# Attention probabilities of a Trainium2 block: the transposes move from TensorE to VectorE blocks and a pass through DRAM

## Chip, core and metric

One NeuronCore of a Trainium2 chip runs the whole program. The metric is the device time of one execution in microseconds, the median of several runs. Beside it stands one profiled execution, from whose trace all rows below are taken.

## What is computed

A transformer block on x of shape (8, 512, 256), all in float32: attention with 16 query heads in 4 groups of keys and values, then a mixture of 64 experts with 6 chosen per token by capacity 64, plus a shared gated MLP.

```python
x = x + layernorm(attn(layernorm(x)))
x = x + layernorm(ffn(layernorm(x)))

# attn, per batch; D = 128, 16 heads, 4 heads share k and v
q = xn @ wq + bq + pe;  k = xn @ wk + bk + pe;  v = xn @ wv + bv
scores = q @ k.T / sqrt(D), causal
probs = softmax(scores);  out = (probs @ v) reshaped @ wo
# ffn: softmax over 64 logits, top 6; each expert takes its first 64 tokens;
# y = sum_k w_k * expert_k(x) + shared(x)
```

## The kernel before

**Precision.** Float32 accuracy is kept by splitting each operand into a high and a low half of a shorter type. A product is then three matmuls, high x high, high x low and low x high (`mm3`, line 728). For every operand ScalarE rounds the high half (a copy into the shorter type) and another engine subtracts it to get the low one.

**Heads.** The attention part runs over N = 128 heads (8 batches of 16). For head n the queries stand in four blocks of 128 rows, and row block i needs only the first (i + 1) x 128 keys, so the scores of a head are 128 x 128, 256, 384 and 512. The steps of a head are:

- `make_q` (TensorE) with `position` (VectorE adds bias and position, ScalarE rounds q_h, GpSimd subtracts q_l).
- `scores(n, i)`: q against k into one PSUM bank. Block i = 0 takes a short cut: one matmul of 256 columns against k_h and k_l side by side, and one of 128; VectorE joins the two parts (`narrow_rest`, line 1549).
- `maxima(n, i)` (VectorE): causal mask and the row maximum, out of PSUM into the SBUF tile `prob`. Two heads have room there.
- `exponentials(n, i)` (ScalarE): exp with the row sum. `inverse(n, i)` (VectorE): 1/sum. `normalise(n, i)` (GpSimd): prob times the inverse.
- `turn(n, j)` (TensorE, line 805): for key block j the 128x128 blocks of `prob` of all rows i >= j are transposed into a PSUM bank, ten such blocks per head. `turned_high` (ScalarE) and `turned_low` (VectorE) take it out into `pt_h` and `pt_l`.
- `values(u, j)` (TensorE, line 816): v against the turned probabilities of a pair of heads. A unit u is one half of the query rows of a pair: the upper half has the four key blocks 3 to 0, the lower half two. They add up in `bank_o`; `output_high` (ScalarE) and `output_low` (VectorE) take it out, and `project_out(u)` multiplies it by wo into two banks that collect a whole batch.

**Order.** Nothing schedules: `even_step(m)` and `odd_step(m)` of each engine are lists written by hand, and semaphores join them. In step m TensorE makes the scores of head m, turns heads m - 1 and m - 2, multiplies values for unit m - 3 and projects unit m - 4. All products of scores, queries, keys and turns, and the work of the batch behind (router, shared MLP, masks; the table `BESIDE`), pass through a ring of five PSUM banks in the order of `RING_ORDER`. `QUIET` places the layer norms. `pick(b, r)` (VectorE) searches the first 64 tokens of each expert of batch b in eight rounds on 64 lanes. SP issues only the transfers of a batch in this part: x in, x and rows out. Behind the last head come the experts, whose weights SP loads as tiles come free.

## Time and profile before

| | us |
|---|---|
| runs before, median (lowest to highest) | 1376.52 (1375.96 to 1378.51) |
| the profiled execution, its span | 1375.5 |
| TensorE busy | 1303.9 (95%) |
| VectorE busy | 1097.9 (80%) |
| ScalarE busy | 855.8 (62%) |
| GpSimd busy | 796.4 (58%) |
| chain that ended last: TensorE, DMA | 87%, 4% |

A busy share is a mean over stages with different limits. The table of stretches tells more: it gives the busy time of each engine between two times of the span. The chain of waits is followed back from the last instruction. The times of starts show at what spacing TensorE works, since its matmuls overlap.

### The profile page before, as it was taken

Reading aid. Unit: us, or ns where it says so; the run is one execution under the profiler, and the core shown is the slowest. Engines: PE = TensorE matmul, PEld = TensorE weight load, DVE = VectorE, ACT = ScalarE, POOL = GpSimd, SP = SyncE. Lnnn points to the kernel's source line nnn. Section 1 sums busy time; section 2 is a strip of 40 time slices with the busy share of each in tenths; the row PEclk is TensorE's granted clock in tenths of the full one; section 3 lists DMA queues with packets and bytes.
Section 4 is the critical chain, followed back from the end, with each engine's and each line's share of the span. In section 5 each row is a group of like instructions: output and inputs, shape, how many; then the busy total and the mean of one; then the engine's idle time right before and its main releaser. Section 6 shows DMA issues by size and latency. Waiting matters only on the chain.

```text
span 1375.5 us, 26869 instructions
## 1 busy us (share of the span) xinstructions
PE 1303.9 (95%) x8614; PEld 1142.6 (83%) x8614; DVE 1097.9 (80%) x3647; ACT 855.8 (62%) x2322; POOL 796.4 (58%) x1058
## 2 busy tenths in 40 slices
PE   6999999999999999999999999999999999899860
PEld 5898999999999999999999999989999998855530
DVE  7778797889788987989788978898799889744436
ACT  6677666666666666666666666666666666644434
POOL 5666565557555655556555655565555654756646
PEclk9999999999999999999999999999999999999975
DMA  8200000100010001000100001000100015999969
GB/s 294 70 1 16 1 17 9 43 16 17 1 43 24 1 17 43 24 1 17 42 17 10 16 9 36 24 17 1 43 24 1 16 36 158 282 277 295 303 143 292
DMA packets 57402, 92.86 MB, mean 68 GB/s; under 512 B 5841, under 2 KB 38066, under 8 KB 57266
## 3 DMA queue, kind: packets, MB, share of 16 engines
q1 hardware_dynamic: 50114, 78.04, 17.9%
q0 software_dynamic: 7152, 13.11, 4.7%
q8 instruction: 72, 1.18, 0.4%
q14 instruction: 64, 0.52, 0.1%
HBM read 64.65 MB, written 26.49 MB: 66 GB/s over the span
## 4 chain that ended last, share of the span: by engine, by line
PE 87%; DMA 4%; POOL 2%; DVE 2%; issue 2%; ACT 1%; SPq 0%; DVEq 0%; POOLq 0%; ACTq 0%
PE bank_t L726 19%; PE bank_s L726 18%; PE bank_o L726 16%; PE bank_y L726 13%; PE bank_f L726 8%; PE bank_t L812 4%; PE bank_s L812 4%; PE bank_f L812 2%; DMA ffn_sums<-dsum,idx_s 2%; DMA fb<-ffn_sums 1%; POOL ffn_sums L2230 1%; POOL xg L2217 1%; DMA stage<-in_wq 0%; SPq L705 0%; DMA xg<-token_table,idx_g 0%
## 5 line engine op out<-in xcount | busy, mean ns | idle before, releaser
L2058 POOL TENSOR_TENSOR prob<-prob,rinv 128x512 f32<-128x512 f32 (+3 forms) x512 | 362.2, 725 | 250.2 <-DVE rinv L1573 249.7
L1169 ACT ACTIVATE prob<-prob,negmax 128x512 f32<-128x512 f32 (+3 forms) x512 | 283.2, 555 | 19.5 <-DVE negmax L1560 13.7
L2045 POOL TENSOR_TENSOR q_l<-q_sum,q_h 128x128 fp32r<-128x128 f32 x254 | 182.7, 740 | 107.7 <-ACT q_h L1149 104.9
L726 PE MATMUL bank_y<-wo_h,o_h 128*128 128x256 f32 x508 | 145.8, 287 | 0.6 <-DVE o_l L1587 0.6
L726 PE MATMUL bank_y<-wo_l,o_h 128*128 128x256 f32 x508 | 142.0, 280 | 0.0
L726 PE MATMUL bank_y<-wo_h,o_l 128*128 128x256 f32 x508 | 141.9, 279 | 0.0
L1182 ACT ACTIVATE pt_h<-bank_t 128x256 fp32r<-128x256 f32 (+3 forms) x208 | 89.7, 431 | 80.8 <-PE bank_t L812 73.4
L1182 ACT ACTIVATE pt_h<-bank_s 128x512 fp32r<-128x512 f32 (+3 forms) x203 | 88.0, 434 | 79.1 <-PE bank_s L812 73.8
L726 PE MATMUL bank_o<-pt_h,v_h 128*128 128x256 f32 x380 | 135.1, 356 | 0.7 <-DVE o_l L1587 0.7
L726 PE MATMUL bank_o<-pt_l,v_h 128*128 128x256 f32 x380 | 135.4, 356 | 0.0
L726 PE MATMUL bank_o<-pt_h,v_l 128*128 128x256 f32 x380 | 134.7, 355 | 0.0
L1194 ACT ACTIVATE o_h<-bank_o,bkv_s 128x512 fp32r<-128x512 f32 x127 | 87.0, 685 | 40.1 <-PE bank_y L726 21.4
L726 PE MATMUL bank_s<-k_both,q_h 128*128 128x256 f32 (+2 forms) x367 | 106.9, 361 | 3.0 <-DVE v_l L1546 1.6
L1579 DVE TENSOR_TENSOR pt_l<-bank_t,pt_h 128x256 fp32r<-128x256 f32 (+3 forms) x208 | 99.6, 480 | 8.4 <-ACT pt_h L1182 6.8
L1579 DVE TENSOR_TENSOR pt_l<-bank_s,pt_h 128x512 fp32r<-128x512 f32 (+3 forms) x203 | 97.6, 483 | 7.8 <-ACT pt_h L1182 6.3
L1566 DVE CUSTOM_DVE_ANT_0 prob<-bank_s,causal 128x512 f32<-128x512 f32 (+2 forms) x158 | 87.5, 554 | 18.7 <-PE bank_s L726 17.9
L726 PE MATMUL bank_t<-k_both,q_h 128*128 128x256 f32 (+2 forms) x343 | 99.0, 358 | 3.0 <-DVE negmax L1566 1.7
L726 PEld LDWEIGHTS bank_y<-wo_h,o_h 128*128 128x128 f32 x508 | 95.7, 188 | 6.4 <-DVE o_l L1587 0.8
L726 PEld LDWEIGHTS bank_y<-wo_l,o_h 128*128 128x128 f32 x508 | 95.7, 188 | 2.8
L1587 DVE SCALAR_TENSOR_TENSOR o_l<-bank_o,bkv_s,o_h 128x512 fp32r<-128x512 f32 x127 | 95.0, 748 | 3.2 <-ACT o_h L1194 3.2
L1169 ACT ACTIVATION_READ_ACCUMULATOR prob<-prob,negmax 128x1 f32 x512 | 97.1, 190 | 0.0
L726 PEld LDWEIGHTS bank_y<-wo_h,o_l 128*128 128x128 f32 x508 | 95.6, 188 | 0.0
(488 smaller groups left out, 4035.1 us busy)
## 6 DMA issues: line engine op xcount, KB each, us to landing
w_gu<-in_w_in SPq DMA_DIRECT2D x64, 352.0 KB
w_dn<-in_w_out SPq DMA_DIRECT2D x64, 160.0 KB
xio<-in_x SPq DMA_DIRECT2D x16, 512.0 KB, 4.7
token_table<-rows SPq DMA_DIRECT2D x8, 640.0 KB, 3.7
ffn_sums<-keys SPq DMA_DIRECT2D x4, 1024.0 KB
ffn_sums<-ytr SPq DMA_DIRECT2D x16, 256.0 KB, 2.2
fa<-ffn_sums SPq DMA_DIRECT2D x8, 512.0 KB, 7.5
fb<-ffn_sums SPq DMA_DIRECT2D x8, 512.0 KB, 8.2
```

The lines of the kernel that those rows point to most:

```text
L726: return pe.matmul(o, l, r, start=start, stop=stop, skip_group_check=True)
L812: last = pe.transpose(bk[:, (i - j) * P:(i - j + 1) * P], prob[:, r, tri[i] + j * P:tri[i] + (j + 1) * P], ident[:])
L1169: act.activation(p_, p_, ACT.Exp, bias=negmax[:, r, i:i + 1], scale=-1.0, accum_out=rsum[:, r, i:i + 1]).then_inc(exp_made, 1)
L1182: act.activation(pt_of(pt_h, n, j), bk[:, 0:(TT - j) * P], ACT.Copy).then_inc(pt_high, 1)
L1194: act.activation(out_tiles(u)[0], out_bank(u)[:], ACT.Identity, bias=bkv_s[:, 2 * g + 1:2 * g + 2]).then_inc(o_high, 1)
L1566: dve.tensor_tensor_reduce(out=prob[:, r, tri[i]:tri[i + 1]], in0=bk[:, 0:w], in1=causal[:, T - w:T], scale=-1.0, scalar=BIG, op0=ALU.add, ...
L1579: dve.tensor_tensor(l_, bk[:, 0:(TT - j) * P], plain(h_), ALU.subtract).then_inc(taken, 1)
L1587: dve.scalar_tensor_tensor(out=low[:, cols], in0=out_bank(u)[:, cols], scalar=bkv_s[:, 2 * g + 1:2 * g + 2], in1=plain(high[:, cols]), op0 ...
L2045: pool.tensor_tensor(l_[:, cols], sum_of(step)[:, cols], plain(h_)[:, cols], ALU.subtract).then_inc(pos_low, 1)
L2058: pool.tensor_tensor(p_, p_, rinv[:, r, i:i + 1].to_broadcast([P, (i + 1) * P]), ALU.mult).then_inc(prob_made, 1)
L2217: pool.indirect_dma_start(xg[j % NX][:], None, table, bass.IndirectOffsetOnAxis(idx_g[:, j:j + 1].bitcast(U32), 0)).then_inc(dma_g[j % NX] ...
L2230: pool.indirect_dma_start(sums, bass.IndirectOffsetOnAxis(idx_s[:, j:j + 1].bitcast(U32), 0), dsum[j % ND][:], None, compute_op=ALU.add).t ...
```

## The change

The ten transposes of a head leave TensorE for all but the last two heads. In their place:

- `blocks(n, i)`: VectorE transposes `prob` in blocks of 32 x 32 into a tile `raw`, so that each 32x32 block is turned in its place.
- SP stores `raw` to an internal DRAM tensor `turned` (`store_moved`, `store_moved_pair`: four transfers each, one per group of 32 partitions) and loads it back with the blocks in their turned places into `pt_l` (`load_moved`), one load per half of a pair.
- `pieces_high` (ScalarE) rounds `pt_l` into `pt_h`; `pieces_low` (GpSimd) subtracts in place.
- `values` reads the new layout, where the columns of a row block are four runs of 32, and takes one row block of 128 rows per head at a time.
- ScalarE normalises row blocks 3 and 2, GpSimd 1 and 0. VectorE takes two inverses at once (`inverses`). Block i = 0 of the scores loses its short cut.
- Every engine has one `step(m)` in a new order: values of unit m - 5, projection of unit m - 6. SP's transfers of a batch are placed at numbered steps between those of the turning.
- `pick` works on the experts of two batches at once, on 128 lanes.

```diff
-        RING_ORDER = (
-            (("b", 3, 1), ("t", 1, 2), ("t", 0, 2), ("s", 3, 0), ("t", 3, 1), ("b", 0, 0), ("b", 1, 0),
...
+        RING_ORDER = (("b", 0, 2), ("b", 2, 1), ("s", 1, 1), ("v", 0, 5), ("s", 0, 1), ("s", 2, 0), ("b", 3, 1),
+                      ("b", 1, 1), ("s", 3, 0))
...
+            def store_moved(n):
+
+                r, pair = n % 2, n // 2
+                if pair > 1 and not r:
+                    sp.wait_ge(dma_turned[1], 16 * (pair - 1))
+                sp.wait_ge(blocks_made[3], n + 1)
+                sp.wait_ge(blocks_made[2], n + 1)
+                for a in range(NQD):
+                    sp.dma_start(moved[1][pair % 2, a, :, :, r, :].rearrange("b j w -> j b w"),
+                                 raw[1][a * QD:(a + 1) * QD, :, 0, :]).then_inc(dma_raw[1], 16)
...
+            def load_moved(pair, half):
+                sp.wait_ge(dma_raw[half], 16 * NQD * (2 * pair + 2 if half else pair + 1))
+                if pair:
+                    sp.wait_ge(values_in, products(2 * pair - 1 - half, 0))
+                sp.dma_start(plain(pt_l[half][:]).rearrange("p a r w -> p a (r w)"),
+                             moved[half][pair % 2].rearrange("a b j r w -> (b j) a (r w)")
+                             ).then_inc(dma_turned[half], 16)
...
+                if m % 2:
+                    if by_dma(m - 1):
+                        store_moved(m - 1)
+                    if by_dma(m - 2):
+                        load_moved((m - 2) // 2, 0)
+                    if by_dma(m):
+                        store_moved(m)
+                    if by_dma(m - 1):
+                        load_moved((m - 1) // 2, 1)
+                    if by_dma(m):
+                        store_moved_pair(m // 2)
...
-                if i == 0:
-
-                    mm(bk[:, 0:2 * P].rearrange("p (s k) -> p s k", s=2), q_h[:, r, 0:P], k_both[:, :, g % 2, 0:P],
-                       start=True)
-                    mm(bk[:, 0:P], q_l[:, r, 0:P], k_h[:, g % 2, 0:P], stop=True).then_inc(full, 1)
-                    return
...
+            def pieces_high(u):
+                half = half_of(u)
+                act.wait_ge(dma_turned[half], 16 * (u // 2 + 1))
+                for w in pieces_of(half):
+                    act.activation(pt_h[half][:, :, :, w], plain(pt_l[half][:, :, :, w]), ACT.Copy
+                                   ).then_inc(turned_high_made, 1)
...
+            def blocks(n, i):
+
+                r, half = n % 2, i // 2
+                if half and n:
+                    dve.wait_ge(dma_raw[1], 16 * NQD * n)
+                if not half and n > 1 and not r:
+                    dve.wait_ge(dma_raw[0], 16 * NQD * (n // 2))
+                dve.wait_ge(prob_made[i], n + 1)
+                o_ = raw[half][:, :, 0 if half else r, :].rearrange("p b (s c) -> p s b c", c=QD)
+                dve.transpose(o_[:, slot_of(i, 0)::-2] if i else o_[:, 1:2],
+                              prob[:, r, tri[i]:tri[i + 1]].rearrange("p (j b c) -> p j b c", b=NQD, c=QD)
+                              ).then_inc(blocks_made[i], 1)
...
+            def pieces_low(u):
+                half = half_of(u)
+                for k, w in enumerate(pieces_of(half)):
+                    low = pt_l[half][:, :, :, w]
+                    pool.wait_ge(turned_high_made, piece_count(u // 2, half, k))
+                    pool.tensor_tensor(low, plain(low), plain(pt_h[half][:, :, :, w]), ALU.subtract
+                                       ).then_inc(turned_low_made, 1)
```

The order of the instructions shows the move at three places. On TensorE before, in the middle of the attention part, between the queries of one head and the values of a unit (`bank_s`, `bank_t`, `bank_f` are banks of the ring, `ident,prob` is a transpose):

```order
L812 MATMUL bank_t<-ident,prob 128x128 x3
L812 MATMUL bank_s<-ident,prob 128x128 x4
L726 MATMUL bank_t<-k_both,q_h 128x512 x2
L726 MATMUL bank_t<-k_both,q_l 128x512
L726 MATMUL bank_o<-pt_h,v_h 128x2x128
L726 MATMUL bank_o<-pt_l,v_h 128x2x128
L726 MATMUL bank_o<-pt_h,v_l 128x2x128
```

On TensorE after, behind the last value products of a unit:

```order
L801 MATMUL bank_o<-pt_h_82,v_h 128x2x128
L801 MATMUL bank_o<-pt_l_84,v_h 128x2x128
L801 MATMUL bank_o<-pt_h_82,v_l 128x2x128
L801 MATMUL bank_f<-k_both,q_h 128x128 x2
L801 MATMUL bank_f<-k_both,q_l 128x128
L801 MATMUL bank_s<-k_both,q_h 128x384 x2
L801 MATMUL bank_s<-k_both,q_l 128x384
```

The transposes are gone, the values come in pieces of two times 128 columns throughout, and the i = 0 scores are three matmuls of 128 columns. On VectorE before, around the narrow block of scores (`ISA` is the maximum, `negmax` its accumulator):

```order
L1587 SCALAR_TENSOR_TENSOR o_l<-bank_o,bkv_s,o_h 128x512
L1553 TENSOR_TENSOR prob<-bank_s,causal 128x128
L1573 RECIPROCAL rinv<-rsum 128x1
L1579 TENSOR_TENSOR pt_l<-bank_t,pt_h 128x256
L1560 ISA prob,negmax<-bank_s,prob 128x128
L1560 ISA negmax 128x1
L1573 RECIPROCAL rinv<-rsum 128x1 x2
L1579 TENSOR_TENSOR pt_l<-bank_f,pt_h 128x384
```

On VectorE after, around the same block of a later step (`raw_80` holds row blocks 3 and 2, `raw_79` blocks 1 and 0):

```order
L1599 STREAM_TRANSPOSE raw_80<-prob 128x4x4x32
L1599 STREAM_TRANSPOSE raw_80<-prob 128x3x4x32
L1637 TENSOR_TENSOR x_l<-bank_s,x_h 128x512
L1588 RECIPROCAL rinv<-rsum 128x2
L1580 ISA prob,negmax<-bank_t,causal 128x256
L1580 ISA negmax 128x1
L1580 ISA prob,negmax<-bank_f,causal 128x128
L1588 RECIPROCAL rinv<-rsum 128x2
L1617 SCALAR_TENSOR_TENSOR o_l<-bank_o,bkv_s,o_h 128x512
L1599 STREAM_TRANSPOSE raw_79<-prob 128x2x4x32
```

The subtractions out of PSUM became block transposes from SBUF, and the inverses came together. On SP before, one batch of the attention part:

```order
L638 DMA xio<-in_x 128x4x256
L622 DMA out<-xio 128x4x256
L627 DMA ffn_sums<-ytr 128x2x256
L632 DMA token_table<-rows 128x4x320
L650 DMA xio<-in_x 128x4x256
```

On SP after, one pair of heads within a batch (`pt_l_84` and `pt_l_83` are the tiles of the upper and the lower half):

```order
L647 DMA out<-xio 128x4x256
L667 DMA turned<-raw_80 32x4x224 x4
L684 DMA pt_l_83<-turned 128x4x192
L667 DMA turned<-raw_80 32x4x224 x4
L684 DMA pt_l_84<-turned 128x4x448
L676 DMA turned<-raw_79 32x4x192 x4
L696 DMA xio<-in_x 128x4x256
```

Fourteen transfers of a pair stand between two transfers of the batch.

## Rows read from the trace of the kernel before

**Rows 1.** Stretches: start:end length, busy of PE, PEld, DVE, ACT, POOL, clock, DMA share, GB/s.

```profile
30.00:37.00 7.00, 4.39 (x15) 3.37 (x16) 6.90 (x20) 3.73 (x10) 7.00 (x7) 0.76 0.95 336
...
523.20:669.90 146.70, 146.70 (x987) 133.95 (x986) 125.95 (x417) 95.16 (x259) 83.47 (x118) 1.00 0.06 20
...
1160.00:1170.00 10.00, 9.42 (x67) 8.52 (x67) 8.01 (x19) 3.21 (x6) 0.10 (x1) 1.00 0.46 121
```

**Rows 2.** Timeline of TensorE in a steady stretch: start us, us, engine, line, instruction.

```profile
602.59 0.28 PE L726 MATMUL bank_s<-k_both,q_h 128*128 128x256 f32 x1
602.71 0.23 PE L726 MATMUL bank_s<-k_both,q_l 128*128 128x128 f32 x1
602.77 0.45 PE L726 MATMUL bank_t<-xn_h,wq_h 128*128 128x512 f32 x1
...
611.25 0.60 PE L812 MATMUL bank_s<-ident,prob 128*128 128x128 f32 x4
611.60 0.71 PE L726 MATMUL bank_t<-k_both,q_h 128*128 128x512 f32 x2
612.15 0.39 PE L726 MATMUL bank_t<-k_both,q_l 128*128 128x512 f32 x1
612.38 0.28 PE L726 MATMUL bank_y<-wo_h,o_h 128*128 128x256 f32 x1
```

**Rows 3.** The chain of waits by line, and one group of the transposes.

```profile
by line: PE bank_t L726 19.5%; PE bank_s L726 18.5%; PE bank_o L726 16.0%; PE bank_y L726 13.1%; PE bank_f L726 8.2%; PE bank_t L812 4.1%; PE bank_s L812 4.0%; PE bank_f L812 2.0%; issue 1.8%; DMA ffn_sums<-dsum,idx_s 1.6%; DMA fb<-ffn_sums
...
L812 PE MATMUL bank_t<-ident,prob 128*128 128x128 f32 x515 | 90.4, 273 | 0.0
```

**Rows 4.** Timeline of TensorE in a router step.

```profile
1110.61 0.31 PE L726 MATMUL bank_s<-gw,x_h 128*128 128x128 f32 x1
1110.75 0.24 PE L726 MATMUL bank_s<-gw,x_l 128*128 128x64 f32 x1
```

**Rows 5.** Groups of VectorE: count, busy us, mean ns, idle before.

```profile
L1573 DVE RECIPROCAL rinv<-rsum 128x1 f32<-128x1 f32 x512 | 72.6, 152 | 17.6 <-ACT prob L1169 17.2
L1659 DVE MAX8 first<-keys 64x8 f32<-64x576 f32 x56 | 41.3, 738 | 0.0
L1579 DVE TENSOR_TENSOR pt_l<-bank_t,pt_h 128x512 fp32r<-128x512 f32 x53 | 36.3, 685 | 0.0
L1579 DVE TENSOR_TENSOR pt_l<-bank_t,pt_h 128x128 fp32r<-128x128 f32 x54 | 15.5, 287 | 1.7 <-ACT pt_h L1182 1.3
```

**Rows 6.** Groups of ScalarE, the last with four shapes in one mean.

```profile
L1169 ACT ACTIVATE prob<-prob,negmax 128x512 f32<-128x512 f32 x128 | 91.5, 715 | 3.7 <-DVE negmax L1566 3.2
L1169 ACT ACTIVATE prob<-prob,negmax 128x384 f32<-128x384 f32 x128 | 78.0, 610 | 1.1 <-DVE negmax L1566 0.9
...
L1182 ACT ACTIVATE pt_h<-bank_t 128x256 fp32r<-128x256 f32 (+3 forms) x208 | 89.7, 431 | 80.8 <-PE bank_t L812 73.4
```

**Rows 7.** Groups of GpSimd.

```profile
L2058 POOL TENSOR_TENSOR prob<-prob,rinv 128x512 f32<-128x512 f32 x128 | 133.2, 1041 | 224.6 <-DVE rinv L1573 224.4
L2045 POOL TENSOR_TENSOR q_l<-q_sum,q_h 128x384 fp32r<-128x384 f32 x127 | 129.4, 1019 | 0.0
L2058 POOL TENSOR_TENSOR prob<-prob,rinv 128x384 f32<-128x384 f32 x128 | 107.2, 838 | 8.7 <-DVE rinv L1573 8.6
L2045 POOL TENSOR_TENSOR q_l<-q_sum,q_h 128x128 fp32r<-128x128 f32 x127 | 58.7, 462 | 107.7 <-ACT q_h L1149 104.9
```

**Rows 8.** DMA issues (count, KB each, us to landing), and two issues on SP's timeline.

```profile
xio<-in_x SPq DMA_DIRECT2D x16, 512.0 KB, 4.7
token_table<-rows SPq DMA_DIRECT2D x8, 640.0 KB, 3.7
fb<-ffn_sums SPq DMA_DIRECT2D x8, 512.0 KB, 8.2
out<-xio SPq DMA_DIRECT2D x7, 512.0 KB, 2.9
...
1117.85 0.44 SPq L667 DMA_DIRECT2D xio<-in_x  x1
```

More of the change, by code:

```diff
@@ L264, in build @@
         dma_f = [sem(f"dma_f{b}") for b in range(NB)]
[L265 removed]
+        dma_onto = sem("dma_onto")
         zero_made = sem("zero_made")
@@ L616, in sync_program @@
             sp.dma_start(table[NT:NT + 1, :], zero_f[0:1, 0:ROW]).then_inc(dma_zero, 16)
-            for n in range(6, len(pieces)):
-                load_piece(n)
             def store_x2(b):
@@ L751, in make_k @@
                     pe.wait_ge(taken, u)
+                if b and g == 0:
+                    for c in range(EC):
+                        _, _, split_, u = use("tx", b, c)
+                        pe.wait_ge(split_, u + 1)
                 project(bk, wkv_h, wkv_l, 2 * g * P).then_inc(full, 1)
@@ L819, in values @@
                 g, half = h // QPG, half_of(u)
-                for r in range(2):
-                    _, _, low, use_ = use("t", n + r, j)
-                    pe.wait_ge(low, use_ + 1)
+                if by_pe(n):
+                    for r in range(2):
+                        _, _, low, use_ = use("t", n + r, j)
+                        pe.wait_ge(low, use_ + 1)
+                else:
+                    pe.wait_ge(turned_low_made, piece_count(n // 2, half, 0 if j > 1 else 1))
                 if j == UNIT_KEYS[half][0]:
@@ L1335, in odd_step @@
[L1335 to L1341 removed]
+            for m in range(N + 5):
+                step(m)
             def gate_out(step):
@@ L1850, in half @@
+                quiet_step(m, 1)
+                taken_out(m - 1, 0)
+                quiet_step(m - 7, 0)
+            for m in range(N + 8):
+                step(m)
             def half(k):
```

533 lines of the change are left out of this document (222 added, 311 removed), and 13 rows, old and new, of tables (BESIDE, RING_ORDER).

## The prediction

> **What bounds the kernel now.** I read the stretches first [rows 1]. From about 45 us on one batch of 16 heads takes 146.7 us, and in the stretch shown TensorE is busy for all of it at a granted clock of 1.00, while VectorE is busy 125.95, ScalarE 95.16 and GpSimd 83.47 us; the transfers fill 6% of the DMA engines. Five more stretches of 146.7 us read alike. Next the chain of waits [rows 3]: its attention part is TensorE's matmuls on line 726 and its transposes on line 812, one behind another, with hardly a wait. So here TensorE's own time sets the end, and an instruction taken from it is worth what it spaces the next one by. That I read from starts in a steady stretch [rows 2], since matmuls overlap and their means mislead: 512 columns space 0.23 us (612.15 to 612.38), 256 columns 0.12 (602.59 to 602.71), 128 columns 0.06 (602.71 to 602.77). Four transposes space 0.35 (611.25 to 611.60), and the pair of 512 columns behind them takes 0.55 where two alone take 0.46, so four cost 0.44, or 0.11 each. The chain agrees: 4.1, 4.0 and 2.0% of 1375.5 us are 139 us on 1280 transposes, 0.1085 each.
>
> **The change, part by part.** *TensorE, taken away.* Heads 0 to 125 lose their ten transposes: 126 x 10 x 0.1085 = **-136.7 us**, all of it on the path. The last two heads keep theirs.
>
> *TensorE, dearer.* The scores of the first query block (i = 0) go back from a matmul of 256 columns and one of 128, spaced 0.18 in all [rows 2], to three of 128, each with a weight load of its own. Three times 0.06 would be 0.18 again; but where the router changes weights at every short matmul, one of 128 columns spaces the next by 0.14 [rows 4]. Three cost between 0.18 and 0.42 us; I take 0.33, which is the 0.11 of the transposes, also 128 columns with new weights each. That is 0.15 on 128 heads, **+19 us** (0 to +31). The products with the values are cut from 512 columns into two of 256: 2 x 0.12 against 0.23, **+1 us**. Their moving operand now comes in runs of 32 elements; no row shows such a view, so a slowdown there is open, and I take none, since the first i = 0 matmul, which reads its 256 columns as two runs of 128, kept the full spacing of 0.12 [rows 2].
>
> So one batch on TensorE becomes 146.7 - 160 x 0.1085 + 16 x 0.15 = **131.8 us**, 8.2 a head, if nothing else is slower.
>
> *VectorE.* It loses the low halves out of PSUM (four a head, 0.685 us at 512 down to 0.287 at 128 columns, 1.94 a head), two of four inverses (0.152 each), the extra addition for the narrow block (taken as one 128-column operation, 0.287), and, on average over two batches, half of some 15 picks of 0.74 [rows 5]: 16 x (1.94 + 0.30 + 0.29) + 5.5 = 46 us a batch. It gains four block transposes a head, of 512 to 128 elements. No row shows one; the nearest are the same four sizes in one pass, 1.94 us a head, slope (0.685 - 0.287) / 384 = 1.04 ns an element. With that price VectorE ends at 126 - 46 + 31 = **111 us** a batch, under TensorE's 132. At two passes an element, the other end, it is 1.33 us a head more, 132 us: level with TensorE. I take one pass. The Trainium skill (VectorE: DVE Perf Modes, The three transpose paths) gives 311 ns for a 128x128 block transpose of 16-bit data; ten such pieces would be 3.1 us a head and VectorE at 130 us a batch, an estimate from that figure alone.
>
> *ScalarE.* Gone are four high halves a head, 0.431 us in the mean. New are the normalisations of blocks 3 and 2, priced as exponentials of the same shape, 0.715 + 0.610, and per pair three copies of 768, 768 and 1024 elements: at 0.82 ns an element beyond 512 these are 0.925, 0.925 and 1.135, 1.49 a head [rows 6]. 95.2 + 16 x (1.325 + 1.49 - 1.724) = **113 us**. *GpSimd* loses those two normalisations (1.041 + 0.838) and gains the subtraction of the low pieces: q_l shows 0.462 for 128 and 1.019 for 384, so 1.86 for 768 and 2.41 for 1024, 6.1 a pair [rows 7]. 83.5 + 16 x (3.06 - 1.88) = **102 us**. All three stay below 132, but each at 77 to 86%, where only VectorE was before, at 86%, with TensorE never waiting for it.
>
> *DRAM.* Per pair of heads SP now issues 12 stores (two times 448 KB, once 384 KB) and 2 loads (896 and 384 KB): 14 issues at some 0.4 us, 6 of 16.5 us, cover enough. Rows: a store of 512 KB lands in 2.9 us, one of 640 KB in runs of 1.25 KB in 3.7, a load of 512 KB in 4.7 [rows 8]. What counts is the one loop that closes over it: ScalarE's two copies for a pair (2.06), then in its order the normalisation of block 3 (0.72), the exponential of block 0 (0.40 by that slope) and the normalisation of block 2 (0.61), VectorE's transpose of block 2 (0.55), the stores (three issues of 0.4, then 2.9) and the load (4.7 plus 384 KB at the 336 GB/s of [rows 1], 5.9), which releases the copies of the next pair. Sum 14.3 us a pair against TensorE's 16.5: covered, with 2 us to spare. The stores move 1.25 MB and the loads as much, 2.6 MB in 16.5 us, half of those 336 GB/s.
>
> *SP's queue.* SP waits in order, so the row and x transfers of a batch now stand among the turning's DMAs; each was put some steps behind its producer. If one waits, the stores behind it wait, then the load, then ScalarE's copies.
>
> *Filling and emptying.* Values follow their scores by five heads, not three. The work of two more heads moves from the start to the end. At the start VectorE, not TensorE, is full (6.90 of 7.00 us, TensorE 4.39 at a mean clock of 0.76 [rows 1]), so there TensorE idles more; at the end the last pair must pass DRAM and then the last two heads through PSUM. Of the last 10 us before the experts TensorE idled 0.6. I estimate five more steps at the start with some 1.3 us idle each, and as much at the end: **+12 us** (0 to +25). The expert part is untouched.
>
> **Sum.** It is made on the profiled execution, 1375.5 us of span; the median of the runs is 1376.5, 1 us above it. 1375.5 - 136.7 + 19 + 1 + 12 = 1271. For in-order engines at 85% I add 0.6 us a batch, +5 (0 to +25): 1276, and 1277 on the scale of the median.
>
> **Rivals.** (a) *VectorE takes over.* The block transposes run at two passes, or its waits between them add up: 132 us busy a batch plus the 4 to 8 us that it cannot help waiting for scores, 136 to 140, 4 to 8 over TensorE's. Eight batches: 1308 to 1340. For it: nothing in the rows prices this instruction. Against: the shapes are plain.
>
> (b) *The loop through DRAM takes over, and the kernel is slower.* Its price is the latency of two transfers. Where the DMA engines are full, 512 KB took 8.2 us [rows 8]; a store at 8.2 + 1.2 and a load at 8.2 + 1.2 make the loop 4.3 + 18.8 = 23.1 us a pair, 6.6 over TensorE, on 63 pairs 416 us: 1690. It decides from 16.5 us a pair; from 18.1 (100 us lost on 63 pairs) the gain is gone, and at 20 the time is some 1500. For it: single-buffered landing tiles, stores that must land before the load starts. Against: the engines would be half full, not full.
>
> (c) *A transfer that permutes is far slower than one that copies.* If these count as such, (b) happens at once and many times over: at 19 times 2.9 and 5.9 us a pair takes 170 us, the kernel over 10,000. The Trainium skill (VectorE: DVE Perf Modes, The three transpose paths) warns that a plain copy transposing by strides is 19 times slower than the crossbar's when the innermost destination stride is large. Against: every run here is contiguous, 768 to 1792 bytes, and the store of 1.25 KB runs landed in 3.7 us [rows 8].
>
> (d) *It costs less than I book.* Three short score matmuls at 0.18, no stalls, filling for nothing: 1376.5 - 136.7 + 1 = 1241, up to 1255.
>
> (e) *The gain is given back by small waits* of every engine on the others, some 13 us a batch: no change.
>
> **How the numbers follow.** Forecast (TensorE still the bound, 1255 to 1305): 0.54. (a) to 1350: 0.21. (b): 0.13. (c): 0.01. (d): 0.07. (e): 0.04. The likeliest gives 1277. The range takes the forecast, (a) and the upper part of (d), 1246 to 1350; (b), (c), (e) and the rest of (d), 0.2 together, stay out. Within 0.2% of 1376.5 (2.8 us), which is what a measurement of this kernel can tell from no change, I put 0.04; faster 0.82, slower 0.14.
>
> **What would show it.** Right: a batch of 130 to 135 us with TensorE busy in nearly all of it; the i = 0 scores spaced about 0.33; the block transpose of 512 elements at 0.65 to 0.75 us; the stores landing in 2 to 3 us, the large load in 5 to 6; ScalarE's copies not waiting for the DMA. (a) shows as TensorE waiting for scores banks or VectorE's outputs, with transposes above 1 us; (b) as ScalarE's copies waiting on the DMA tile in every pair; SP's order as waits of several us in SP's queue just ahead of a store. The +12 for filling is wrong if the time between the last q and the first expert weights behind it grows by over 20 us.

## The result: 0.8% faster, not 7%

| | us, median | ratio to before, 95% interval |
|---|---|---|
| before, in the same rounds | 1378.51 | |
| after | 1370.03 | 0.9925 (0.9905 to 0.9945) |
| forecast | 1277 (1246 to 1350) | 0.93 |

One of the seven runs after took 3015.8 us and counts in no ratio; the ratios are estimated from the other runs, so they are not exactly the quotients of the medians. The sign was right and the size was not: 8.5 us came of the 99.5 that were forecast, and the time lies outside the range. The profiled execution after has a span of 1369.2 us. Its page begins and chains like this (busy time by engine; then the chain that ended last, by engine and by line):

```profile
PE 1222.8 (89%) x8250; PEld 1090.0 (80%) x8250; DVE 1020.6 (75%) x3198; ACT 949.8 (69%) x2267; POOL 940.5 (69%) x991
...
PE 49%; DVE 17%; DMA 11%; POOL 7%; issue 6%; SPq 4%; ACT 4%; DVEq 0%; POOLq 0%; ACTq 0%
PE bank_t L801 13%; PE bank_s L801 12%; PE bank_o L801 10%; PE bank_y L801 8%; PE bank_f L801 5%; DMA turned<-raw 4%; POOL pt_l L2056 2%; DMA ffn_sums<-dsum,idx_s 2%; DVE prob L1580 2%; DVE raw L1599 2%; DMA xio<-in_x 2%; SPq L676 2%; DVE stat L1504 2%; DMA pt_l<-turned 2%; DMA fb<-ffn_sums 1%
```

No engine has become the bound: TensorE's busy time fell by 81 us, and the span by 6. In the chain TensorE holds half where it held 87%, and the rest is spread over every other engine and the DMA. To see the loss in one place, cut the span at VectorE's low half of an output (one a head): the first, the 17th and the 113th stand at 59.3, 184.4 and 1041.0 us, the last at 1150.2. So the second row holds six batches (columns as in [rows 1]):

```profile
0.00:59.30 59.30, 43.71 (x199) 36.64 (x200) 38.66 (x110) 36.74 (x81) 28.54 (x38) 0.90 0.84 268
184.40:1041.00 856.60, 811.17 (x5624) 758.40 (x5623) 689.28 (x2136) 644.03 (x1507) 615.29 (x655) 0.99 0.58 168
...
1041.00:1150.20 109.20, 94.30 (x620) 84.91 (x618) 84.58 (x260) 75.95 (x183) 70.63 (x72) 0.95 0.66 194
1150.20:1369.20 219.00, 153.87 (x1007) 100.00 (x1007) 114.44 (x410) 93.05 (x264) 126.56 (x123) 0.87 0.92 256
```

The same cuts of the kernel before stand at 49.2, 180.0, 1060.7 and 1165.9. So the start cost 4.4 us more, six batches took 856.6 instead of 880.7, 24 less where 86 were forecast, and from there to the end it took 328.2 instead of 314.8. A batch is 142.8 us, against 146.7 [rows 1] and a forecast of 132.4. TensorE stands still for 856.6 - 811.2 = 45.4 us of the six, where before it never did. What it waits for there (us in total, times, longest):

```profile
PEld bank_y L801 <- DVE o_l L1617: 36.7, 18, 4.0
PE bank_y L801 <- DVE o_l L1617: 31.6, 15, 3.9
DVE stat L1504 <- DMA xio<-in_x: 21.3, 6, 4.5
DVE raw L1599 <- DMA turned<-raw: 19.6, 25, 2.4
ACT pt_h L1230 <- DMA pt_l<-turned: 17.2, 16, 2.7
...
PE bank_s L801 <- POOL k_both L2035: 5.0, 3, 2.1
```

About 32 us are the output projection waiting for the low half of the output (the PEld row, its weight loads, shows the same waits), 10 the first scores of a batch waiting for the keys (k_both, three banks together: 5.0, 3.5 and 1.8). The other rows are waits one step further back: VectorE for the load of x, VectorE's block transposes for the stores to DRAM, ScalarE's copies for the loads from DRAM. They are the suspects.

The first suspect has its whole story in four rows of one timeline (start us, us; waited time and releaser in brackets): SyncE issues a pair's four stores, then the load of x; it lands after 4.5 us; VectorE has stood before the statistics for 3.4; the output's low half comes behind them, and TensorE has waited 2.8.

```profile
649.51 1.77 SPq L676 DMA_DIRECT2D turned<-raw  x4
651.38 0.40 SPq L696 DMA_DIRECT2D xio<-in_x  x1
...
655.93 1.40 DVE L1504 BATCH_NORM_STATS2 stat<-xio 128x6 f32<-128x256 f32 x4 [3.43 <-DMA xio<-in_x]
657.92 0.73 DVE L1617 SCALAR_TENSOR_TENSOR o_l<-bank_o,bkv_s,o_h 128x512 fp32r<-128x512 f32 x1
...
658.71 0.58 PE L801 MATMUL bank_y<-wo_h,o_h 128*128 128x256 f32 x1 [2.77 <-DVE o_l L1617]
659.09 0.41 PE L801 MATMUL bank_y<-wo_l,o_h 128*128 128x256 f32 x1
659.30 0.41 PE L801 MATMUL bank_y<-wo_h,o_l 128*128 128x256 f32 x1
```

The last rows also show what a wait costs beyond itself: behind it 256 columns are spaced 0.21 us (659.09 to 659.30), where at the full 2.4 GHz it is 0.12 [rows 2]: TensorE, having stood still, comes back at the lower of its two levels, 1.2 GHz (granted clock 0.50 from 659 to 661). The 5 us from 660 on read a mean granted clock of 0.83. What the granted clock falls short of full adds up to 12.0 us over the six batches, where it was nothing in the kernel before.

### The profile page after: what moved, and what is told of

Read it like the earlier page. It is cut to its first block, busy times and chain, and to the rows that moved or that the text cites. A ratio compares the mean times of both kernels' runs of the same rounds, so it can differ in the third digit from the quotient of the medians.

```text
span 1369.2 us, 27054 instructions
## 1 busy us (share of the span) xinstructions
PE 1222.8 (89%) x8250; PEld 1090.0 (80%) x8250; DVE 1020.6 (75%) x3198; ACT 949.8 (69%) x2267; POOL 940.5 (69%) x991
## 4 chain that ended last, share of the span: by engine, by line
PE 49%; DVE 17%; DMA 11%; POOL 7%; issue 6%; SPq 4%; ACT 4%; DVEq 0%; POOLq 0%; ACTq 0%
PE bank_t L801 13%; PE bank_s L801 12%; PE bank_o L801 10%; PE bank_y L801 8%; PE bank_f L801 5%; DMA turned<-raw 4%; POOL pt_l L2056 2%; DMA ffn_sums<-dsum,idx_s 2%; DVE prob L1580 2%; DVE raw L1599 2%; DMA xio<-in_x 2%; SPq L676 2%; DVE stat L1504 2%; DMA pt_l<-turned 2%; DMA fb<-ffn_sums 1%
## 5 line engine op out<-in xcount | busy, mean ns | idle before, releaser
L2056 POOL TENSOR_TENSOR pt_l<-pt_l,pt_h 128x768 fp32r<-128x768 f32 x189 | 381.4, 2033 | 83.3 <-ACT pt_h L1230 82.9
L1209 ACT ACTIVATE prob<-prob,negmax 128x384 f32<-128x384 f32 (+3 forms) x512 | 280.8, 549 | 1.4 <-DVE negmax L1580 1.4
L1599 DVE STREAM_TRANSPOSE raw<-prob 128x512 f32<-128x512 f32 x504 | 234.0, 491 | 39.7 <-DMA turned<-raw 39.6
L2048 POOL TENSOR_TENSOR prob<-prob,rinv 128x256 f32<-128x256 f32 (+1 forms) x256 | 127.4, 510 | 147.9 <-DVE rinv L1588 147.7
L1216 ACT ACTIVATE prob<-prob,rinv 128x512 f32<-128x512 f32 (+1 forms) x256 | 168.8, 659 | 43.6 <-DVE rinv L1588 43.4
L1230 ACT ACTIVATE pt_h<-pt_l 128x768 fp32r<-128x768 f32 x189 | 165.3, 907 | 29.3 <-DMA pt_l<-turned 29.3
L801 PEld LDWEIGHTS bank_o<-pt_h,v_h 128*128 128x128 f32 x633 | 120.6, 190 | 15.1 <-POOL pt_l L2056 14.5
L1243 ACT ACTIVATE o_h<-bank_o,bkv_s 128x512 fp32r<-128x512 f32 x127 | 86.6, 682 | 59.3 <-PE bank_o L801 58.7
L801 PEld LDWEIGHTS bank_o<-pt_h,v_l 128*128 128x128 f32 x633 | 121.2, 191 | 0.0
L801 PEld LDWEIGHTS bank_o<-pt_l,v_h 128*128 128x128 f32 x633 | 120.7, 191 | 0.0
L1580 DVE CUSTOM_DVE_ANT_0 prob<-bank_t,causal 128x384 f32<-128x384 f32 (+3 forms) x209 | 100.7, 492 | 18.5 <-PE bank_t L801 18.1
L1580 DVE CUSTOM_DVE_ANT_0 prob<-bank_s,causal 128x384 f32<-128x384 f32 (+3 forms) x200 | 93.5, 476 | 25.8 <-PE bank_s L801 25.4
L801 PE MATMUL bank_t<-k_both,q_h 128*128 128x512 f32 (+3 forms) x418 | 105.4, 334 | 6.5 <-POOL k_both L2035 3.5
L801 PE MATMUL bank_s<-k_both,q_h 128*128 128x384 f32 (+3 forms) x400 | 98.3, 327 | 12.4 <-POOL k_both L2035 5.0
```

Source lines behind the costliest of these rows:

```text
L801: return pe.matmul(o, l, r, start=start, stop=stop, skip_group_check=True)
L1209: act.activation(p_, p_, ACT.Exp, bias=negmax[:, r, i:i + 1], scale=-1.0, accum_out=rsum[:, r, i:i + 1]).then_inc(exp_made[i], 1)
L1216: act.activation(p_, p_, ACT.Copy, scale=rinv[:, r, i:i + 1]).then_inc(prob_made[i], 1)
L1230: act.activation(pt_h[half][:, :, :, w], plain(pt_l[half][:, :, :, w]), ACT.Copy).then_inc(turned_high_made, 1)
L1243: act.activation(out_tiles(u)[0], out_bank(u)[:], ACT.Identity, bias=bkv_s[:, 2 * g + 1:2 * g + 2]).then_inc(o_high, 1)
L1580: dve.tensor_tensor_reduce(out=prob[:, r, tri[i]:tri[i + 1]], in0=bk[:, 0:w], in1=causal[:, T - w:T], scale=-1.0, scalar=BIG, op0=ALU.add, ...
```

## Experiments

x_early, k_early and stat2_late stand on the changed kernel, and all the others contain x_early. "Six batches" is always the time from the 17th to the 113th low half of an output, read as above; the medians are of runs, with the ratio to the kernel before.

| run | median | ratio (95% interval) | six batches | TensorE idle in them |
|---|---|---|---|---|
| after | 1370.0 | 0.9925 (0.9905, 0.9945) | 856.6 | 45.4 |
| x_early | 1341.9 | 0.9721 (0.9692, 0.9749) | 834.1 | 29.4 |
| k_early | 1385.4 | 1.0067 (1.0036, 1.0098) | 875.4 | 54.5 |
| stat2_late | 1373.3 | 0.9954 (0.9928, 0.998) | 859.0 | 44.8 |
| three | 1363.3 | 0.9896 (0.9861, 0.993) | 844.9 | 36.3 |
| project_later | 1349.0 | 0.9782 (0.9752, 0.9812) | 833.8 | 29.7 |
| k_first | 1343.3 | 0.9751 (0.9728, 0.9774) | 828.9 | 24.8 |
| two_short | 1352.6 | 0.9804 (0.9779, 0.9829) | 840.2 | 37.7 |
| spare_copy | 1409.7 | 1.0223 (1.017, 1.0275) | 879.1 | 61.5 |
| light (work left out) | 1337.7 | 0.9713 (0.9689, 0.9737) | 829.2 | 26.3 |
| norm_pool | 1378.3 | 0.9998 (0.9976, 1.002) | 866.8 | 50.0 |
| x_k | 1344.8 | 0.9768 (0.9749, 0.9786) | 829.6 | 26.2 |
| x_k_norm | 1375.0 | 0.9975 (0.9957, 0.9993) | 860.1 | 48.8 |
| no_norm1 (work left out) | 1342.7 | 0.9759 (0.9714, 0.9804) | 830.8 | 25.8 |
| x_split | 1341.3 | 0.9747 (0.9693, 0.9802) | 830.2 | 24.7 |
| x_kk | 1335.9 | 0.9679 (0.9657, 0.9701) | 823.5 | 21.1 |
| all_three | 1333.6 | 0.9665 (0.9645, 0.9686) | 829.3 | 22.6 |
| all_again (the same kernel) | 1334.5 | 0.9677 (0.9645, 0.9708) | 821.9 | 19.2 |
| quarter (work left out) | 1305.5 | 0.9479 (0.9461, 0.9498) | 806.7 | 8.9 |

The two profiles of one kernel, all_three and all_again, differ by 7.4 us in the six batches and by 0.9 in the medians: a difference of under 8 us between two single profiles shows nothing by itself.

### One place earlier: x_early

```diff
@@ SyncE's loop over steps
-                if 1 <= b < 7 and h == 8:
-                    next_x(b)
...
+                    if 1 <= b < 7 and h == 7:
+                        next_x(b)
                     if by_dma(m):
                         store_moved_pair(m // 2)
```

> Edit of the changed kernel: SyncE's load of the next batch's x is issued one place earlier, ahead of the stores of the pair of heads 6 and 7 instead of behind them. Nothing else changes. Theory 1 (three stalls a batch on top of about 133 us of TensorE's own work): VectorE stands 3.4 to 4.5 us at the statistics of x for that load, and TensorE then 2.6 to 4.0 us at the output projection, in six batches, 18 us in all, and a few us of half clock behind each. With the load some 6 us earlier it has landed when VectorE gets there: -18 to -24 us, 1346 to 1352. Theory 2 (all engines are too full, so a wait that is taken away comes back at the next place): within 6 us of the changed kernel, 1364 to 1372. Theory 3 (TensorE's own work grew, by the strided values operand and the short scores): no change at all.

Measured: 28 us less, a little over the upper end of theory 1. The timeline of x_early shows the load ahead of the stores, landed when VectorE comes to the statistics, which now stand without a wait:

```profile
636.61 0.45 SPq L696 DMA_DIRECT2D xio<-in_x  x1
639.31 1.85 SPq L676 DMA_DIRECT2D turned<-raw  x4
...
642.39 1.41 DVE L1504 BATCH_NORM_STATS2 stat<-xio 128x6 f32<-128x256 f32 x4
```

In the six batches 22.5 us are gone, 16.0 of them idle time and 6.5 of busy time (811.2 to 804.7 for the same 5624 matmuls), which is the clock behind the waits: what it falls short of full went from 12.0 to 5.1 us. Theory 3 falls: nothing of TensorE's work was touched.

### The keys, and the lump behind the normalisation: k_early, stat2_late, three

```diff
@@ k_early: the table of steps beside the heads
-(14, 0): ("gu", 1, 2), (15, 2): ("k", 0)
+(14, 0): ("k", 0), (15, 2): ("gu", 1, 2)
@@ stat2_late: the table of quiet steps
-(4, 2): ("stat2",)
+(6, 1): ("stat2",)
```

> Edit: in the table of steps beside the heads, the keys projection of the next batch's first group changes places with a shared gate-and-up step, so that it comes some 2 us earlier on TensorE and VectorE. Theory 1: the wait of the next batch's first scores for GpSimd's low half of the keys (1.6 to 2.2 us in each of seven batches, 11 to 13 us, and little clock behind it) goes: -8 to -13 us, 1357 to 1362. Theory 2: the wait moves to the gate-and-up step or to VectorE, within 4 us of the changed kernel. Theory 3: no change.

> Edit: VectorE's statistics of the sum x2 (1.8 us) move from the middle of a step, ahead of the output low half, to the end of the same step, behind it. Theory 1a (it is the place that counts: the output low half is late because 1.8 us stand ahead of it): TensorE's wait of 1.8 to 2.9 us at the output projection there goes in seven batches, -10 to -16 us, 1354 to 1360. Theory 1b (it is the sum that counts: in these three steps VectorE has 6.5 us of token work on top of the heads' and less than 3 us of slack, so the wait comes back one step later): within 4 us of the changed kernel, the wait seen at the next output projection.

> The three edits together. Theory 1 with 1a: -38 to -50 us, 1320 to 1332. Theory 1 with 1b: -27 to -38, 1332 to 1343. Theory 2 (slack is gone everywhere): less than 12 us of gain, above 1358. Theory 3 (own work): no change. If theory 1 holds, a steady batch reads 134 to 137 us with TensorE at 99%.

k_early is 15 us slower than after. Its timeline of GpSimd shows why: the gate's low half now stands ahead of the keys' low half, and both behind a normalisation that waits 3.3 us for VectorE. The keys moved forward on one engine and backward on another.

```profile
422.05 0.61 POOL L2048 TENSOR_TENSOR prob<-prob,rinv 128x256 f32<-128x256 f32 x1 [3.26 <-DVE rinv L1588]
422.62 0.72 POOL L2083 TENSOR_TENSOR a_l<-ytr,a_h 96x256 fp32r<-96x256 f32 x1
423.30 1.42 POOL L2035 TENSOR_TENSOR k_both<-q_sum,k_both 128x128 fp32r<-128x128 f32 x2
```

stat2_late is within 4 us: theory 1b of its expectation. The low half that waited behind the statistics came in time, and the next one was late instead, behind the normalisation of 2.6 us:

```profile
620.82 1.36 DVE L1504 BATCH_NORM_STATS2 stat<-xio 128x6 f32<-128x256 f32 x4
...
625.33 2.60 DVE L1511 TENSOR_SCALAR rows<-xio,mv,nw 128x256 f32<-128x256 f32 x4 [0.17 <-POOL nw L2064]
...
628.13 0.72 DVE L1617 SCALAR_TENSOR_TENSOR o_l<-bank_o,bkv_s,o_h 128x512 fp32r<-128x512 f32 x1
```

three is x_early with the loss of k_early in it. Its time lies in the band of theory 2, but not for that theory's reason: x_early alone had gained 28 us, so slack was not gone everywhere.

### Is it VectorE's sum? project_later, k_first, two_short, light

```diff
@@ project_later: TensorE's step
-                if has(m - 6):
-                    project_out(m - 6)
                 beside(m - 1, 2)
                 if has(m - 1):
                     scores(m - 1, 1)
+                if has(m - 6):
+                    project_out(m - 6)
@@ k_first: VectorE's step (on GpSimd likewise ahead of normalise, at m % NQ == NQ - 1)
+                if m % NQ == 0:
+                    taken_out(m - 1, 2)
                 if by_dma(m - 2):
                     blocks(m - 2, 3)
                     blocks(m - 2, 2)
-                taken_out(m - 1, 2)
+                if m % NQ:
+                    taken_out(m - 1, 2)
@@ light: VectorE's block transposes
+                if i < 2:
+                    dve.transpose(o_[:, 1 - i:2 - i, 0:1], prob[...][:, :, 0:1]).then_inc(blocks_made[i], 1)
+                    return
```

> On top of x_early (1341.9 us, 0.9721 of the kernel before): on TensorE the output projection of a head moves behind the projection beside the heads and the scores of block 1, that is 0.35 to 1.75 us later in its step; VectorE and all others keep their order. Theory 1 (the remaining stalls at the output projection, 1.8 us in every batch and 2.8 us in every second, come of an output low half that is late while there is other TensorE work to be done): the wait shrinks by what is put ahead of it, -6 to -14 us, 1328 to 1336. Theory 2 (it is a matter of VectorE's sum over three steps): the wait turns up behind it, at the values or at the next scores, within 4 us of x_early.

> On top of project_later, at the first step of each batch only: VectorE takes the next keys out ahead of two block transposes (1.16 us), and GpSimd writes their low half ahead of a normalisation that waits for VectorE. The run k_early had put GpSimd's low half of a gate ahead of the keys, and the wait grew from 1.6 to 2.2 to 2.7 to 4.0 us. Theory 1: the keys are 1.2 us earlier, and the wait of 1.6 to 2.2 us in seven batches falls to 0.4 to 1.0: -6 to -10 us from project_later. Theory 2: the two block transposes that are now 0.75 us later make the next pair's values wait instead: within 3 us.

> On top of x_early: the scores of block 0 are a matmul of 256 columns and one of 128 again, as in the kernel before, with VectorE's addition of 0.29 us a head brought back. It prices one term of the forecast (+19 us for three short matmuls, 0 to +31): the three are spaced 0.28 us in the trace against 0.18, 0.10 to 0.15 a head, 13 to 19 us. Theory 1 (TensorE's own 133 us a batch still set the time): -10 to -17 us, 1325 to 1332. Theory 2 (VectorE, which gets 4.6 us a batch more, sets it in the stalls): 0 to +10 us, 1342 to 1352.

> On top of x_early; leaves out most of the block transposes of query blocks 1 and 0: of each only one piece of 32 columns is turned, so the probabilities of these blocks are not turned whole; every store, load and matmul stays. VectorE loses about 0.5 us a head, 8 a batch; TensorE's work is the same to the instruction. Theory V (TensorE's own 133 us are paced by VectorE, whose lumps it waits for): the waits at the output projection and for the keys shrink from 5.6 us a batch to 1 to 3, and little clock is lost: -18 to -35 us, 1307 to 1324. Theory P (TensorE's own time sets the end, the waits left are latencies): within 5 us of 1342.

project_later gained nothing (7 us slower by the medians, level in the six batches): the waits moved from the output projection to the transposes of x2 and to the scores, as theory 2 has it, though 7 us is more than its 4. k_first took 6 us off project_later, about the lower end of its theory 1. two_short put the scores of block 0 back to two matmuls. It lost 11 us, against theory 1 of its expectation. By their spacing the two matmuls are indeed cheaper (0.18 us a head against 0.28 for the three, 10 us in six batches), but TensorE, waiting for a VectorE that has 0.2 us a head more to do (713 against 693 us), stood still longer (37.7 us against 29.4) and lost more to the clock behind it (12.0 against 5.1), so its busy time fell by 2 us only. That looked as if VectorE's sum were the bound. light says no: VectorE's busy time in the six batches fell from 693 to 667 us, and the median by 4 us only, which is not clear of the noise.

```profile
183.20:1012.40 829.20, 802.92 (x5625) 751.96 (x5623) 667.02 (x2138) 639.73 (x1507) 615.79 (x655) 0.99 0.59 173
```

So a longer VectorE costs, and a shorter one does not pay. Its waits show why it cannot work ahead: from x_early to light, those for scores, queries and keys out of TensorE grew from 58 to 70 us, and the 18 us for stores to DRAM stayed. Neither theory of that expectation is the whole truth.

### Single lumps: norm_pool, x_k, x_k_norm, no_norm1, x_split, x_kk, all_three

```diff
@@ norm_pool: GpSimd, ahead of its addition of x, in place of VectorE
+                    for i in range(TT):
+                        last = pool.tensor_scalar(rows[:, i, 0:E], rows[:, i, 0:E], mv[:, i, 0:1], nw[:, 0, i:i + 1],
+                                                  ALU.subtract, ALU.mult)
@@ no_norm1: VectorE's normalisation of the output rows
-                for i in range(TT):
+                for i in range(1):
@@ x_split: quiet steps; norm2 does rows 0 and 1, norm2b rows 2 and 3
-(4, 2): ("stat2",), (5, 2): ("norm2",)
+(6, 1): ("stat2",), (5, 2): ("norm2",), (6, 2): ("norm2b",)
@@ x_kk: x_k, and on TensorE
+                if m % NQ == 0:
+                    beside(m - 1, 2)
                 if has(m - 6):
                     project_out(m - 6)
-                beside(m - 1, 2)
+                if m % NQ:
+                    beside(m - 1, 2)
```

x_k is k_first without project_later; x_k_norm adds norm_pool to it; all_three is x_split and x_kk together.

> On top of x_early, all work kept: GpSimd normalises the output rows of a batch itself (four operations of 256 columns) before it adds x, where VectorE did it for 2.08 us. Theory V: the wait behind that lump (1.8 us in each batch, 2.8 in every second) falls to 0 to 1, with the clock behind it: -10 to -18 us, 1324 to 1332. If GpSimd's own order is as full (it gets some 2.5 to 3 us in one step, ahead of the low halves of the turned pieces): the values wait for those instead, within 5 us, or up to 10 us slower.

> On top of x_early, the keys' order of k_first without the later output projection: VectorE takes the first keys of a batch out ahead of two block transposes, GpSimd writes their low half ahead of a normalisation. In k_first this took 5 us from project_later over the steady batches. Theory V: the keys' wait falls by 0.9 to 1.6 us in seven batches, -5 to -10 us, 1332 to 1337. Else within 4 us of x_early.

> x_k and norm_pool together, all work kept. Theory V: the sum of the two, -15 to -28 us from x_early, 1314 to 1327. If GpSimd is as full: 1335 to 1350.

> On top of x_early; leaves out three quarters of VectorE's normalisation of a batch's output rows (one of four operations stays, the other rows are added unscaled): VectorE loses 1.6 us a batch, all of it in one place ahead of GpSimd's addition and the statistics. In the run light VectorE lost 8 us a batch, spread evenly over the heads, and the time fell by 4 us only. Theory L (what TensorE waits for is 3 to 4 us of token work that stand together in VectorE's order within one head, against a slack of 1 to 2 us; VectorE cannot work ahead, since its scores come from TensorE step by step): the wait of 1.8 us in each batch, 2.8 in every second, falls by 1.5 or goes: -10 to -16 us, 1326 to 1332, more than light for a fifth of the work. Theory V (VectorE's sum over a batch): a fifth of light's gain, within 2 us of 1342.

> On top of x_early, all work kept: the statistics of x2 at the end of the step (as in stat2_late) and the normalisation behind them (2.6 us) in two halves, one step apart. Theory L: stat2_late failed because 1.8 and 2.6 us then stood together; with the half at 1.3 the wait falls from 1.8 to some 0.5: -8 to -13 us, 1329 to 1334. Theory V: within 4 us of x_early.

> On top of x_k (1344.8 us, steady batches 4 us shorter than x_early's in the profile): at the first step of a batch TensorE projects the keys ahead of the output projection, 1.4 us earlier. The wait for the keys read 1.63 us in all seven batches of x_k, whatever else the batch held, so a chain of four engines (TensorE, VectorE, ScalarE, GpSimd) sets it. Theory L: it falls to 0.2 to 0.6, -7 to -10 us in the steady batches. Theory V: no change.

> x_split and x_kk together, all work kept. Theory L: -15 to -25 us from x_early, 1317 to 1327, a steady batch at 134 to 137 us. Theory V: 1338 to 1348.

norm_pool lost 36 us, and x_k_norm 30 against x_k. GpSimd took 4.84 us for the four operations (VectorE 2.08) where I had put in 2.5 to 3, and VectorE then waited for the addition behind them, 5.1 us in the batch shown where it was 0.5:

```profile
620.42 4.84 POOL L2096 TENSOR_SCALAR rows<-rows,mv,nw 128x256 f32<-128x256 f32 x4
625.41 2.34 POOL L2079 TENSOR_TENSOR xio<-xio,rows 128x1024 f32<-128x1024 f32 x1
```

x_k, no_norm1 and x_split are each 3 to 5 us shorter in the six batches, which is less than two profiles of one kernel differ, and no faster by their medians. Theory L had put 10 to 16 us on no_norm1 and 8 to 13 on x_split; it fails in both. x_kk, the keys earlier on all four engines of their chain, gained 6 us on x_early by the medians and 11 in the six batches, where the wait for the keys fell from 10.2 to 3.0 us. all_three has it as well: 1334 us, between its two theories; with x_kk it is the fastest complete version, 3.2% under the kernel before by the repeat.

### The loop through DRAM: spare_copy, all_again, quarter

```diff
@@ spare_copy: one more transfer per pair
+                        sp.dma_start(spare[m // 2].rearrange("p (i e) -> p i e", i=TT), x_rows[0]).then_inc(dma_spare, 16)
@@ quarter: load_moved
-                sp.dma_start(plain(pt_l[half][:]).rearrange("p a r w -> p a (r w)"),
-                             moved[half][pair % 2].rearrange("a b j r w -> (b j) a (r w)")
+                sp.dma_start(plain(pt_l[half][:, 0:1]).rearrange("p a r w -> p a (r w)"),
+                             moved[half][pair % 2, 0:1].rearrange("a b j r w -> (b j) a (r w)")
```

> On top of x_early: SyncE issues one more transfer per pair of heads, 512 KB from DRAM to DRAM, which nothing uses; the DMA engines carry 1 MB more on 2.6 MB a pair. It asks how near the loop through DRAM is to setting the time. Theory 1 (the loop of 14 to 15 us a pair has some 2 us to spare): the landings get 0.5 to 2 us longer, and the time rises by 0 to 25 us, 1342 to 1367. Theory of the tight loop: each us of landing counts in full on 63 pairs, +60 to +250 us.

> The kernel all_three once more, in five rounds, as the base for quarter on the same chip and for a narrower interval: 1331 to 1340 us, 0.964 to 0.970 of the kernel before.

> On top of all_three; leaves out three quarters of each load of turned pieces (only the first of four groups of 32 queries' columns comes back; the rest of the tile stays zero); stores, copies, subtractions and matmuls stay. It asks what the loop through DRAM still costs. The forecast held the loop covered (14.3 us a pair against TensorE's 16.5). If so: 0 to -5 us. If the loop shares in the waits that are left (the copies wait 15 times for a load, VectorE's block transposes 20 times for a store, in the steady part of x_early, 33 us together): -8 to -25 us. spare_copy, the opposite, cost 68.

spare_copy cost 68 us, at the lower end of the tight loop and far over the other. quarter gave 29 us, more than either of its cases. The waits of VectorE's block transposes for a store tell how: this row is of the six batches of spare_copy:

```profile
DVE raw L1604 <- DMA turned<-raw: 76.1, 41, 5.4
```

and these of all_again's:

```profile
DVE raw L1611 <- DMA turned<-raw: 20.5, 23, 2.2
ACT pt_h L1237 <- DMA pt_l<-turned: 18.0, 17, 2.6
...
PE bank_y L802 <- DVE o_l L1629: 11.0, 14, 2.1
```

The same waits of quarter, where that of the copies is gone:

```profile
PE bank_y L802 <- DVE o_l L1629: 4.3, 8, 1.3
...
DVE raw L1611 <- DMA turned<-raw: 1.7, 4, 0.9
```

And its stretch of six batches:

```profile
180.90:987.60 806.70, 797.76 (x5624) 748.65 (x5623) 691.75 (x2135) 636.52 (x1507) 615.70 (x655) 1.00 0.45 119
```

With smaller loads the 96 KB stores land in 1.9 us where they took 2.9 (5.4 in spare_copy), the copies no longer wait, and a batch is 806.7 / 6 = 134.5 us. Its matmuls take 133.0 us a batch almost without a wait. The stores themselves are the same in these runs; what differs is how busy the DMA engines are while they fly. One pair each of all_again, spare_copy and quarter, from the issue of the first 96 KB store to the landing of the last (DMA share and GB/s stand last):

```profile
664.10:668.80 4.70, 4.70 (x35) 4.44 (x35) 4.26 (x15) 3.46 (x9) 2.10 (x4) 1.00 0.96 329
710.40:717.40 7.00, 7.00 (x52) 6.55 (x51) 4.26 (x15) 5.17 (x13) 4.28 (x5) 1.00 0.94 306
670.30:673.50 3.20, 3.20 (x28) 3.08 (x26) 2.95 (x8) 2.27 (x8) 1.40 (x3) 1.00 0.62 167
```

Over the 48 pairs of the six batches the mean share there is 0.88, 0.94 and 0.64, where the six batches as a whole read 0.60, 0.64 and 0.45: SyncE issues these stores close behind the large load (896 KB, in quarter 224; in spare_copy the extra 512 KB stand between), so they fly while the engines are nearly full. How much of the 29 us comes of the faster stores and how much of the shorter loads, these runs don't part.

## Why the prediction was wrong

**Where the 93 us went.** From the forecast, 1277, to 1370: 28 us are the place of one load (x_early). 8 us are the orders that all_three mends, 6 of them the keys (x_kk). 29 us are given back when the loads of the loop through DRAM are made smaller (quarter; it leaves work out, so no complete version has shown this gain). The other 28 are left even in quarter: 12 in the six batches (806.7 against 6 x 132.4), the rest at the start and the end.

**TensorE taken away, -136.7:** right. What is left costs 133.0 us a batch in quarter, where it hardly waits; forecast 131.8.

**TensorE dearer.** Three short score matmuls cost less than booked: here 610.91 to 611.19, 0.28 us a head against 0.18 [rows 2], so +0.10 on 128 heads, 13 us and not 19; two_short, with the two matmuls in the new order, has the same difference (timeline of after, TensorE):

```profile
608.41 0.28 PE L801 MATMUL bank_o<-pt_h,v_h 128*128 128x256 f32 x1
608.52 0.28 PE L801 MATMUL bank_o<-pt_l,v_h 128*128 128x256 f32 x1
...
610.91 0.33 PE L801 MATMUL bank_f<-k_both,q_h 128*128 128x128 f32 x2
611.08 0.28 PE L801 MATMUL bank_f<-k_both,q_l 128*128 128x128 f32 x1
611.19 0.57 PE L801 MATMUL bank_s<-k_both,q_h 128*128 128x384 f32 x2
```

The values in runs of 32 elements are spaced 0.12 as assumed; but I booked 1 us for the whole kernel where the 0.01 falls on 96 cut matmuls of every batch. By the mean spacing of the six batches (240 at 0.120 against 96 at 0.230 and 48 at 0.118) it is 1.1 us a batch, some 8 in all.

**The other engines:** right in their sums, by the second row of the stretches above divided by six: VectorE 114.9 (forecast 111), ScalarE 107.3 (113), GpSimd 102.5 (102). The new instructions, by group (mean ns behind the busy time):

```profile
L1599 DVE STREAM_TRANSPOSE raw<-prob 128x512 f32<-128x512 f32 x126 | 86.6, 687 | 7.7 <-DMA turned<-raw 7.7
...
L1599 DVE STREAM_TRANSPOSE raw<-prob 128x128 f32<-128x128 f32 x126 | 38.5, 306 | 0.0
...
L1230 ACT ACTIVATE pt_h<-pt_l 128x768 fp32r<-128x768 f32 x126 | 105.6, 838 | 29.3 <-DMA pt_l<-turned 29.3
...
L2056 POOL TENSOR_TENSOR pt_l<-pt_l,pt_h 128x768 fp32r<-128x768 f32 x126 | 233.0, 1849 | 83.3 <-ACT pt_h L1230 82.9
```

The block transpose runs at one pass, (687 - 306) / 384 = 0.99 ns an element, no more than the 1.04 ns of the subtractions of [rows 5]. The Trainium skill (Vector Engine (DVE) Microarchitecture Reference, 3.8 The reshape front-end and per-opcode configuration) says that the transpose sustains one element per cycle and lane, and the trace agrees as far as that slope goes. The estimate of 130 us for VectorE came of multiplying a time for one 128x128 piece, fixed cost included, by ten: the four transposes of a head take 1.96 us, not 3.1.

**DRAM: covered, with 2 us to spare.** This step failed. The transfers were sized well (columns as in [rows 8]):

```profile
turned<-raw SPq DMA_DIRECT2D x504, 112.0 KB, 2.1
pt_l<-turned SPq DMA_DIRECT2D x63, 896.0 KB, 4.8
turned<-raw SPq DMA_DIRECT2D x252, 96.0 KB, 2.5
pt_l<-turned SPq DMA_DIRECT2D x63, 384.0 KB, 3.6
```

With these landings the loop that I closed, from the copies to the load, would even sum to 12.4 us a pair, and yet 16 of the 48 copies of an upper half waited for their load in the six batches: a sum of latencies leaves out what waits ahead of each of them. And there is a second loop: VectorE's block transposes write into two single tiles, one for each half, and each is free only when its last stores have landed. VectorE waited for them 25 times, 19.6 us; 21 of these waits, 18.1 us, stand ahead of the 256-column transpose, the first into the tile of the lower half, which has to wait until the 96 KB stores of the pair before have landed. quarter and spare_copy show that the transfers are not covered: minus 29 and plus 68 us. That the engines would be half full was right as a mean (a share of 0.58 in the six batches of after) and wrong where it counts, while those stores fly.

**SP's queue.** I wrote that each transfer of a batch was put some steps behind its producer, and thought of nothing but SP waiting. The load of x stood too far back for its consumer: behind a pair's stores, which wait for VectorE's last transpose of head 6 or 7, and the same VectorE asks for x one step later. 28 us.

**Filling and emptying, +12.** Too little. By its own terms (16 heads' transposes 17.4 less, their scores 2.4 more, half of the 12) the 17th low half was to come 9 us before the 180.0 of the kernel before; it came 4 behind it. From the 113th low half to the end it was to be some 7 us shorter in the same way, and was 13 longer. (The split between the two is rough, since over one head's scores more now stand ahead of the 17th low half; together they are 34 us off.) At the end the chain of waits runs through DRAM: the upper stores of the last pair that goes this way take 2.0 us, their load 4.9 from 1125.7 on, the low pieces 4.2, and only at 1135.8 come the values. SyncE's first expert weights stand behind that load, 19.6 us behind the last q (1114.0 to 1133.6) where it was 0.4 (1143.8 to 1144.2); the forecast had named over 20 us more as the sign of a wrong term, and it is 19.2. In quarter the stretch from the 113th low half is 1302.1 - 987.6 = 314.5, so 10.8 of all_again's 325.3 hang on the loads there. The cause of the rest was not tried.

**The small waits, +5.** The term that failed by most. A batch of after has 142.8 us, of which 133.0 are TensorE's work by quarter, 7.6 standing still and 2.2 more busy time, 2.0 of it the lower clock behind the waits: 9.8 us a batch where I had put 0.6.

**The rivals.** (e), small waits that give back some 13 us a batch, came nearest, and it had a chance of 0.04; but it named no place, and what happened had places. (a) is half out: the block transpose takes one pass, VectorE is busy for 80% of the six batches, and light took 26 us from it for 4. But TensorE waiting for VectorE's outputs, one of its signs, did show, 32 of 45 us, and VectorE itself had waited 21 us for x and 20 for stores. (b) did not take over, yet its mechanism is in the kernel. (c) is out: the stores landed in 2.1 and 2.5 us. (d) is out.

**What would show it.** The forecast asked for ScalarE's copies not waiting for the DMA, for spacings and for landings. It named waits of several us in SP's queue ahead of a store; what counted was what stood behind such a store.

## What to carry to other kernels

When the bound engine is made 10% faster, ask of every in-order queue which instruction stands ahead of the one that it now needs sooner, SyncE's loads above all: list, for each load, what is issued ahead of it and when its consumer comes, not only when its producer is done. Engines at 72 to 80% of a batch are no reserve if they get their work from the bound engine step by step: one lump or one late transfer stops it, and evenly spread relief gave next to nothing back here. A loop through DRAM has as many loops as it has single buffers; close each of them, and ask how full the DMA engines are while its transfers fly, not in the mean.
